# Attention and expert block: which operand of the product with the values is stationary

## What was changed

The product with the values has its operands exchanged. Each matmul now has the probabilities of one head, 128 by 128, as the stationary operand, and streams 17 columns of `va`: 16 value columns and one of ones. Queries come out on partitions and 16 heads lie beside each other in the bank, 32 columns apart. ScalarE's copy to `osb` and TensorE's four transposes are gone; VectorE divides straight out of the bank of the products. The division of the second sequence of a group stands earlier in VectorE's order (after the first maxima of a step) and that of the first sequence one place earlier. TensorE waits for the division, where it waited for the copy, before it overwrites the bank.

```diff
@@ scalar
-                def values(g, b):
-
-                    if g:
-                        wait(act, pe_PV, g.times(UNITS, 4 * b + 4))
-                        act.activation(osb[b][:, :, :], bPV[:, :].rearrange("p (a t) -> p a t", a=QUADS),
-                                       ACT.Copy).then_inc(a_os, 1)
-
...
-                values(g4, 1)
                 scores(1)
...
-                values(g3, 0)
                 scores(5)
@@ tensor
-            def turn_values(dst, g, b):
-
-                wait(pe, a_os, g.times(GB, b + 1))
-                for a in range(QUADS):
-                    last = pe.transpose(dst[:, a * P:(a + 1) * P], osb[b][:, a, :], identf[:, :])
-                last.then_inc(pe_OT, 1)
...
-                    if g and s == 2:
-
+                    if g and s == 3:
                         wait(pe, v_h1, g.times(1))
                         wait(pe, a_V, g.times(1, 4) if group(n, i - 1) else NG)
-                        turn_values(bM1, g, 1)
-                    if g and s == 3:
                         wait(pe, v_on, g.times(GB, GB))
                         turn4(bM1, on).then_inc(pe_oT, 1)
...
-                    g = group(n, i - 3)
-                    if g and s == 6:
-                        wait(pe, a_q1, g.times(1, 4) if group(n, i) else NG)
-                        wait(pe, v_qr, g.times(1, 4) if group(n, i) else NG)
-                        wait(pe, v_on, g.times(GB, -1))
-                        turn_values(bM0, g, 0)
-
                     g, u = shift_unit(n, i, s, PV_LAG)
                     if g:
                         b = u // QUADS
                         if u == 0:
                             wait(pe, a_V, g.times(1, 1))
                         if u % QUADS == 0:
-                            wait(pe, a_os, g.times(GB, b))
+                            wait(pe, v_on, g.times(GB, b))
                         wait(pe, p_sel, g.times(UNITS, u + 1))
                         for j in range(4):
                             hh = (u % QUADS) * 4 + j
-                            last = pe.matmul(bPV[32 * j:32 * j + 32, (u % QUADS) * S:(u % QUADS + 1) * S],
-                                             va[g.slot][:, b, hh, :], pt[u % 4][:, j, :], start=True, stop=True)
+                            last = pe.matmul(bPV[:, hh * 2 * DK:hh * 2 * DK + DK + 1], pt[u % 4][:, j, :],
+                                             va[g.slot][:, b, hh, 0:DK + 1], start=True, stop=True)
                         last.then_inc(pe_PV, 1)
@@ vector
-                def divide(g, b, bank):
+                def divide(g, b):
 
-                    src = bank[:, :].rearrange("p (h c) -> p h c", h=H)
-                    wait(dve, pe_OT, g.times(GB, b + 1))
+                    src = bPV[:, :].rearrange("p (h c) -> p h c", h=H)
+                    wait(dve, pe_PV, g.times(UNITS, QUADS * (b + 1)))
+                    if b == 0:
+                        wait(dve, pe_oT, g.times(1))
...
                 maxima(0)
                 if g6:
                     weigh(g6)
+                if g4:
+                    divide(g4, 1)
...
                 maxima(2)
-                if g4:
-                    divide(g4, 1, bM1)
...
                 maxima(4)
                 if nxt:
                     stats1(nxt)
+                if g3:
+                    divide(g3, 0)
                 maxima(5)
...
                 maxima(6)
-                if g3:
-                    divide(g3, 0, bM0)
```

More of the change, by code:

```diff
@@ L197, in attention_phase @@
         pt = [sb(f"pt{i}", [P, 4, S], F32) for i in range(4)]
-        osb = [sb(f"os{i}", [P, QUADS, S], F32) for i in range(GB)]
         rec = sb("rec", [P, GB, H], F32)
@@ L233, in attention_phase @@
         pe_bias, v_bias = sem("pe_bias"), sem("v_bias")
[L235 to L238, removed]
+        pe_T, pe_Q, pe_K, pe_V, pe_S, pe_mT, pe_C, pe_PV, pe_oT, pe_O, pe_x2T, pe_lg, pe_rk = (
+            sem("pe_" + n) for n in ("T", "Q", "K", "V", "S", "mT", "C", "PV", "oT", "O", "x2T", "lg", "rk"))
+        a_xth, a_q1, a_q2, a_k1, a_k2, a_V, a_exp, a_nm, a_oth, a_x2t, a_ex = (
+            sem("a_" + n) for n in ("xth", "q1", "q2", "k1", "k2", "V", "exp", "nm", "oth", "x2t", "ex"))
         v_st1, v_mv1, v_ve1, v_xn, v_xtl, v_qr, v_kr, v_mx, v_rec, v_on, v_otl = (
@@ L465, in from_bank @@
                                    ).then_inc(signal, 1)
-                g0, g2, g3, g4, g5, g6 = (group(n, i - k) for k in (0, 2, 3, 4, 5, 6))
+                g0, g2, g4, g5, g6 = (group(n, i - k) for k in (0, 2, 4, 5, 6))
                 if g0:
@@ L635, in step @@
                         wait(pe, v_qr, g.times(1))
-                        wait(pe, v_on, g.back(4).times(GB, 1))
                         turn4(bM0, xn).then_inc(pe_T, 1)
```

## The computation

```python
h = take(weight, x)                                   # (32, 128, 256)
q, k, v = (einsum('hkd,bsd->bhsk', w, layernorm(h)) for w in (q_w, k_w, v_w))
attn = softmax(where(causal, einsum('bhqk,bhsk->bhqs', q, k) / 4, -inf))
attn_out = einsum('bhqs,bhsk->bhqk', attn, v)         # the product with the values
h = h + einsum('hdv,bhsv->bsd', o_w, attn_out)
h = h + experts(layernorm(h))
```

## Baseline

| | |
|---|---|
| time, median of 3 | 643.12 us (641.37 to 646.04) |
| the profiled execution | 646.39 us, span 644.5 us |
| TensorE busy | 570.5 us (89%) |
| VectorE busy | 422.7 us (66%) |
| ScalarE busy | 348.5 us (54%) |
| GpSimd busy | 314.3 us (49%) |
| PV matmuls, line 700 | 1024 records, 54.3 us busy, mean 286 ns |

### One profiled run, no edit

The page is one execution under the profiler, slowest core; times in us unless marked ns, Lnnn a source line. Parts: engine busy times, 40 slices in busy tenths (PEclk is TensorE's granted clock), DMA queues, the critical chain, the costliest instruction groups (busy, mean ns, idle before and its releaser), DMA issues. The chain is left out here.

```text
span 644.5 us, 14288 instructions
## 1 busy us (share of the span) xinstructions
PE 570.5 (89%) x5234; PEld 501.0 (78%) x5234; DVE 422.7 (66%) x1090; ACT 348.5 (54%) x708; POOL 314.3 (49%) x381
## 2 busy tenths in 40 slices
PE   3778999999999999998876059999999999999991
PEld 3666778777777877775655049999999999999991
DVE  5356679988888899886764356575756565656521
ACT  2224555555655456454441239495858686767730
POOL 5446777755555566554462261344353526261403
PEclk9678999999999999998995559999999999999997
DMA  7976656655557666655111115324241515010101
GB/s 243 294 203 189 190 167 181 192 154 134 161 138 173 158 181 143 154 172 112 34 35 66 34 51 152 114 87 142 59 158 40 169 29 173 22 50 17 33 1 30
DMA packets 48849, 77.92 MB, mean 121 GB/s; under 512 B 10088, under 2 KB 40802, under 8 KB 45708
## 3 DMA queue, kind: packets, MB, share of 16 engines
q1 hardware_dynamic: 39308, 64.18, 34.7%
q0 software_dynamic: 8704, 12.70, 7.0%
q10 hardware_dynamic: 768, 0.13, 0.1%
HBM read 52.66 MB, written 26.38 MB: 123 GB/s over the span
## 5 line engine op out<-in xcount | busy, mean ns | idle before, releaser
L399 POOL TENSOR_SCALAR_AFFINE_SELECT pt<-pt 128x512 f32<-128x512 f32 x128 | 81.5, 638 | 79.8 <-ACT pt L441 78.8
L1023 POOL DMA_INDIRECT out_dram<-ys,idx_out x48 | 50.6, 1054 | 125.2 <-DVE ys L1217 113.9
L441 ACT ACTIVATE pt<-C 128x512 f32<-128x512 f32 x128 | 76.4, 597 | 63.6 <-PE C L603 63.0
L777 DVE TENSOR_REDUCE mx<-S 128x4 f32<-128x512 f32 x128 | 86.6, 680 | 3.5 <-PE S L589 3.2
L1230 DVE TENSOR_TENSOR hl<-gl,hh 128x324 fp32r<-128x324 f32 x128 | 63.7, 498 | 38.5 <-ACT hh L1064 36.8
L1000 POOL DMA_INDIRECT xs<-h_rows,idx_in x48 | 53.1, 1106 | 15.8 <-issue 13.7
L1064 ACT ACTIVATE hh<-gl 128x324 fp32r<-128x324 f32 x128 | 58.6, 464 | 0.0
L586 PE MATMUL S<-maskb,identb 128*128 128x512 bf16 x128 | 51.2, 400 | 5.0 <-DMA ks<-k_parts 2.0
L700 PE MATMUL PV<-pt,va 128*32 128x128 f32 x1024 | 54.3, 286 | 0.9 <-ACT os L448 0.8
L589 PEld LDWEIGHTS S<-ks,qs 96*128 96x128 bf16 x512 | 40.9, 100 | 16.2 <-issue 1.8
L589 PE MATMUL S<-ks,qs 96*128 96x128 bf16 x512 | 51.4, 224 | 0.0
(11 more groups left out here) (157 smaller groups left out, 1742.3 us busy)
## 6 DMA issues: line engine op xcount, KB each, us to landing
w_raw<-in_L_ffn_W_dram SPq DMA_DIRECT2D x16, 1024.0 KB, 8.4
qs<-q_parts SPq DMA_DIRECT2D x48, 256.0 KB, 4.2
ks<-k_parts SPq DMA_DIRECT2D x48, 256.0 KB, 6.3
q_parts<-qp SPq DMA_DIRECT2D x16, 384.0 KB, 2.5
k_parts<-kp SPq DMA_DIRECT2D x16, 384.0 KB, 2.7
h_rows<-h SPq DMA_DIRECT2D x16, 260.0 KB, 6.5
out_dram<-h SPq DMA_DIRECT2D x16, 256.0 KB, 7.0
xs<-h_rows,idx_in POOLq DMA_INDIRECT x48, 3.0
```

Of the source, the lines that this page charges most:

```text
L399: pool.affine_select(out=buf[:, :, :], in_=buf[:, :, :], compare_op=ALU.is_ge, fill=0.0, base=0, pattern=[[0, 4], [1, S]], channel_multipl ...
L441: act.activation(pt[u % 4][:, :, :], bC[u % 2][:, :].rearrange("p (j t) -> p j t", j=4), ACT.Exp, scale=SCALE).then_inc(a_exp, 1)
L777: dve.tensor_reduce(mx[g.slot][:, 4 * (u % QUADS):4 * (u % QUADS) + 4, u // QUADS], bS[u % 2][:, :].rearrange("p (j t) -> p j t", j=4), AX ...
L1023: pool.indirect_dma_start(out=outf, out_offset=bass.IndirectOffsetOnAxis(ap=idx_out[:, j:j + 1], axis=0), in_=ys[j][:, :], in_offset=None, ...
```

## A guess before measuring

The prediction took TensorE to bound the attention part. From 643 us it added 56 for longer units and took off 12 for transposes, 5 for waits and 3 for the ends: 679 us, range 660 to 695.

## Timing with the edit

Slower: a run takes 10.0% more time than it did.

The changed kernel takes 709.67 us (median of 10 runs, 700.7 to 716.51) against 642.49 us before (639.19 to 647.97): a ratio of 1.1002, interval 1.0951 to 1.1053. The medians are over all ten executions of each kernel, the ratio leaves out a few slow ones of the changed kernel. The direction was forecast; the time lies 31 us above the 679 us that were predicted, and outside the range of 660 to 695. The profiled execution has a span of 703.8 us against 644.5.

A forecast was written before the change was run, and what follows sets the result against it.

The forecast's parts named there:

- The form of the matmul: Product with the values on TensorE: each four-head unit grows by 0.44 us, so 128 units add 56 us.
- the ends: Filling and draining ends, where TensorE has idle time: some units fall there, so 3 us less.
- the gap of 0.10: TensorE's gap ahead of each old four-head unit of the product, counted as 0.1 us and gone after the change.
- What is removed: On TensorE, 32 groups of four transposes save 12 us, and most waits of turning the divided result for VectorE 5.
- VectorE holding the bank: VectorE's division holds the products' bank, but other TensorE matmuls stand before the next product, so nothing is added.

## Looking back

### Why the prediction was wrong

The forecast was 679 us, slower; measured were 709.67. The sum had three parts, and they can be held against runs.

**The form of the matmul, predicted +53 us (56, less 3 for the ends), measured +47.5.** This is the main cause of the slowdown. With the new form alone put into the old dataflow the kernel took 690.44 us (642.93 for the kernel before beside it), and with the old form put back into the changed kernel 662.08 us instead of 709.67. A unit of four heads grew from 0.36 us to 0.81 and more. The reason is that the old unit ran its four heads side by side in four groups of 32 columns: with all four heads sent to one group, and the same weights and streamed columns, a unit took 1.00 us. The new one has the whole array for each head, and its time hardly depends on the columns streamed (0.81 us with 17, 0.84 with 64), so I put it down to the loads of the 128 by 128 weights. The prediction had 0.90 us for the new unit; with 0.81 its own working, less 0.36 and the gap of 0.10, gives the 0.35 us of growth that the full steps showed, where it had 0.44.

That the whole term came so near is partly luck. It took 3 us off for idle time of TensorE in the filling and draining ends. Instead the draining end, from the tenth time that the router's rank products come (once per step) to the first matmul of the experts, grew from 104.1 to 117.0 us with the new form alone: the granted clock there was 0.50 from 360 to 380 us.

The Trainium skill, page "TensorEngine Tiling (Array Packing)", section Key Properties, says that tiles work independently, loads and matmuls in parallel, and the trace agrees, with 0.36 us against 1.00. The Trainium skill, page "TensorEngine Tiling (Array Packing)", section Performance Considerations, pairs a narrow streamed operand with a swap, to make it the stationary one, and with tiling by columns; this change goes the other way, and the runs agree with the page, as the new form cost 47.5 us.

**What is removed, predicted -17 us, measured -13.7.** The kernel with the new matmul took 690.44 us with copy and transposes in place, and 676.74 without them once VectorE's order let nothing wait. In the profiled executions some 3 us of that are two falls of the clock that the first had and the second hadn't.

**VectorE holding the bank, predicted 0, measured +33 us.** This is the step that failed: "other matmuls of TensorE stand between its start and the next product, so I add nothing". Those matmuls were there, but VectorE came late to the division itself, as it had the next group's statistics (1.2 us) to do first. The product of a group's second sequence stood still for 1 us in nearly every step. With only the order of the two exchanged, the stalls went from 10.5 us (60 to 340 us) to none, and the kernel from 709.67 to 676.74 us. That this lies within 3 us of the forecast is luck, as the form was priced 5.5 us too high and the removed work 3.3 too high. I had counted TensorE's time between the products, and never laid VectorE's queue beside it.

The stall was only the smaller part of that price. In the changed kernel the granted clock was 0.91 to 0.96 in every stretch of 40 us from 60 to 340 us, as in five of the nine full steps TensorE ran for 3.4 us at 1.2 GHz. Before it was 1.00 up to 300 us, and with the division earlier it is 1.00 up to 340 in the profiled execution. Without stalls a step took 20.40 us, with a stall 21.55, and with a stall and a fall of the clock 23.1; the mean was 22.41. So a step lost 1.15 us to the stall and 0.86 on average to the clock. That is 18 us in nine full steps; another 6.5 us came back ahead of them and 6.0 behind them.

Stalls are not the only thing that goes with such a fall. With the new matmul in the old dataflow TensorE never waited for the division, and yet the clock fell in two of the nine full steps. What sets a fall off stays open; the stalls made it more frequent.

The Trainium skill, page "TensorE: Matmul & The Clock Gate", Part 1, says that "the default state is throttled, and activity releases the throttle". The runs agree in part: the kernel before had a clock of 0.50 from 360 to 380 us, where TensorE was busy for 2.0 of 20 us; but the changed kernel had 0.59 in that stretch with TensorE busy for all of it.

The terms close, 643 + 47.5 - 13.7 + 33 = 710 us, but only because each is the difference of two neighbouring kernels; that proves nothing. A check that could have failed is that the new dataflow costs the same with either matmul: 709.67 - 690.44 = 19.2 us with the new one, and 662.08 - 642.93 = 19.2 with the old. The waits behind the two are not the same, though: with the old form the products' stalls were 16.3 us from 60 to 340 us, and TensorE also waited for VectorE's maxima.

What stays open: whether the new dataflow could gain with the old, fast matmul. With both the old form and the early division the kernel took 652.59 us, ratio 1.014, as TensorE then waited for VectorE's maxima (11.6 us ahead of the scores); the attention result had no meaning in that run, and part of those waits may come from it. The early division together with 64 streamed columns was not run.

### What to carry to other kernels

Price an exchange of operands by the distance from start to start of the nearest instruction with the new shape, and look whether the old form runs several small matmuls at once in column groups: that is lost with it. When a buffer's consumer becomes another engine, read that engine's queue, not only the producer's: find what stands ahead of the releasing instruction in its order, and move the release up before judging the change. A short stall that returns in every step of a TensorE-bound stage can cost nearly its own length again in clock, as here with 1.15 and 0.86 us a step.

### What the runs showed that I had not expected

- A stall of 1 us in a step of 22 us went, in five of nine steps, with a fall of the clock to 1.2 GHz for about 3.4 us (0.50 from 203.0 to 206.0 us), while TensorE was busy. With the stalls removed the same instructions kept 1.00 up to 340 us in the profiled execution.
- In the draining end no such stall is needed. With 17 streamed columns the clock was 0.59 from 360 to 380 us, with 64 it was 1.00, and the same stretch from the router's tenth rank products to the experts went from 117.5 to 102.4 us. Streaming more columns than the result needs made the kernel 21 us faster, at 0.84 us a unit against 0.81. It was no cure for the full steps, which took 22.77 us against 22.41, with falls of about 7 us in three of nine.
- The two halves of the change, each run alone, add up: 47.5 us for the matmul in the old dataflow and 19 us for the dataflow with the old matmul make 67, and the whole cost 67.
